# Window attention on 32-row and 32-column pieces of the matmul array, with layernorms over eight blocks at a time

## The chip, the cores and the metric

The kernel runs on one core of a Trainium2 chip. The metric is the device time of one execution in microseconds (us); shorter is better. The engines are TensorE (PE in the rows, its weight loads PEld), VectorE (DVE), ScalarE (ACT), GpSimd (POOL) and SyncE (SP).

## What is computed

A tower of one layer over 32 sequences of 512 tokens with 64 features, float32 throughout. Cut to what matters:

```python
h = W[x] + pe                                         # embedding rows, positions
xw = roll(layernorm(h), -64).reshape(-1, 128, 64)     # 128 windows ("blocks") of 128 tokens
q, k, v = split(xw @ qkv_weight.T + qkv_bias)         # 8 heads of 8 features
attn = softmax(q * 8**-0.5 @ k.T + bias[h] + mask)    # per window and head, 128 x 128
h = h + roll(attn @ v @ proj_weight.T + proj_bias, 64)
# then, on layernorm(h): graph-attention gates over 262144 edges and own loops,
# the best two of four experts weighted by a softmax, each gelu(x @ W1 + b1) @ W2 + b2
```

## The kernel before

Each engine runs a program written out by hand and waits on semaphores; nothing is reordered. The stages follow each other:

1. Sorting the edges by target on VectorE, while GpSimd fetches the embedding rows (L310).
2. The attention over 128 blocks, written as `attend(n)` on VectorE (L583), ScalarE (L855) and TensorE (L952), with `n` from -2 to 128. This is what the change rewrites. GpSimd meanwhile does three series of 128 indirect transfers: gathers for the second and the third level of a counting search (L316, L319) and scatters of gating rows (L325). VectorE does the counts between steps: `second_level` after steps 28 to 31, `third_level` after 58 and 59, `addresses` after 61 (L222, L647).
3. 2048 indirect gathers of 128 edges each on GpSimd (L333), with the softmax sums on VectorE and the experts on TensorE beside them, and a short end stage.

In step `n` the softmax of block n+1 stands beside the output of block n and the projection of block n-1. TensorE: input transpose (L955), scores of all eight heads against a key tile in which each head's copy of the keys is masked (`km`, 64 rows by 1024 columns, L962), eight transposes of the probabilities (L967), keys and queries (L973), values (L974), transpose for gating (L984), projection (L986), gating product (L990), eight output matmuls over all 128 rows and columns (L996). In those the value tile of a head has its 8 features and, 64 columns on, ones, so that the sum of the eight products holds the outputs in rows 0 to 63 and each head's denominators in rows 64 to 127. VectorE: reciprocal (L586), product with it (L591), eight instructions that add the bias to a head's scores and keep the least value (L600), the input layernorm's result (L581), the masked key tile (L608), residual sum (L624), statistics (L617 to L631), and small instructions of two reciprocal-root chains (`roots`), one for the layernorm ahead and one for that behind. ScalarE: exponentials (L852), copies of transposed probabilities (L867), and of xT, the values and the queries.

## Time and profile before

| | |
|---|---|
| median of three runs | 4200.29 us (4196.04 to 4200.62) |
| the profiled execution's own time | 4198.17 us |
| its span, first to last instruction | 4196.4 us |
| TensorE matmuls busy | 1299.4 us, 31% of the span |
| VectorE busy | 1834.0 us, 44% |
| ScalarE busy | 850.7 us, 20% |
| GpSimd busy | 2606.0 us, 62% |
| mean granted TensorE clock | 0.592 |

Shares over the span mix the stages: what a step of the attention costs is read within its stretch. In the rows of the trace a float32 matmul stands as two weight loads and two matmuls (two passes); a transpose as one of each. The chain that ended last lies to 49% on GpSimd, 23% on VectorE and 10% on TensorE.

### The profile page before, as it was taken

The page shows a single profiled execution, that of the slowest core. Times are in us where ns is not written, and L with a number is a line of the kernel's source. Part 1 is how long each engine was busy: PE and PEld are TensorE (multiplying, and loading weights), DVE is VectorE, ACT ScalarE, POOL GpSimd, SP SyncE. Part 2 cuts the span into 40 slices and gives each one's busy share as a digit, 9 for nine tenths or more (in the row PEclk, how much of TensorE's full clock was granted, in tenths as well). Part 3 has the DMA queues.
Part 4 walks back from the last instruction along what each step waited for, and adds up shares of the span by engine and source line. Part 5 has one row for each costly group of instructions (what it writes and reads, how often), then busy time and mean ns, then how long its engine had stood idle before and what let it go on. Part 6 is the DMA issues. An engine that isn't in the chain of part 4 may idle for free.

```text
span 4196.4 us, 25994 instructions
## 1 busy us (share of the span) xinstructions
PE 1299.4 (31%) x6519; PEld 961.5 (23%) x6519; DVE 1834.0 (44%) x6228; ACT 850.7 (20%) x2391; POOL 2606.0 (62%) x2695
## 2 busy tenths in 40 slices
PE   0022169989999121121121121122112112112000
PEld 0011057767787010110010010011011001001000
DVE  8999999989997111111121121121121112112157
ACT  0011047667775000000010010010000001001014
POOL 5630055565112777777777777777777777777573
PEclk6555589999998555555555555555555555555555
DMA  2000033000000111111111111111111111111223
GB/s 92 16 12 0 11 20 22 11 12 10 4 4 5 18 32 24 24 38 24 24 38 24 24 37 24 24 26 36 24 24 38 24 24 38 24 24 36 60 72 102
DMA packets 168426, 117.62 MB, mean 28 GB/s; under 512 B 82432, under 2 KB 159029, under 8 KB 167381
## 3 DMA queue, kind: packets, MB, share of 16 engines
q0 software_dynamic: 86112, 37.70, 7.7%
q1 hardware_dynamic: 82165, 78.27, 5.9%
q8 instruction: 53, 0.87, 0.1%
q14 instruction: 96, 0.79, 0.1%
HBM read 62.46 MB, written 53.33 MB: 28 GB/s over the span
## 4 chain that ended last, share of the span: by engine, by line
POOL 49%; DVE 23%; issue 17%; PE 10%; DMA 1%; ACT 0%; SPq 0%; DVEq 0%; POOLq 0%
POOL room L333 46%; DVE room L395 5%; DVE room L396 5%; PE bank L996 3%; PE four L962 3%; DVE attn_room L600 2%; POOL late L347 2%; DVE late L608 2%; PE four L967 1%; DVE rden L586 1%; PE bank L990 1%; DVE room L481 0%; DVE cnt_f L482 0%; PE bank L973 0%; POOL a_tab L325 0%
## 5 line engine op out<-in xcount | busy, mean ns | idle before, releaser
L333 POOL DMA_INDIRECT room<-node_rows,src_i x2048 | 1941.7, 948 | 624.0 <-issue 624.0
L688 DVE TENSOR_TENSOR lg<-room 128x256 f32<-128x256 f32 x32 | 13.6, 425 | 2110.3 <-DMA room<-node_rows,src_i 2110.3
L1020 PE MATMUL bank<-xT,w_sb 65*128 65x512 f32 x256 | 230.2, 1081 | 2009.0 <-ACT xT L889 2009.0
L1020 PEld LDWEIGHTS bank<-xT,w_sb 65*128 65x128 f32 x256 | 78.3, 321 | 2125.1 <-ACT xT L889 2023.5
L894 ACT ACTIVATE four<-ex 128x256 f32<-128x256 f32 x32 | 12.4, 387 | 2262.4 <-DVE ex L702 2262.4
L852 ACT ACTIVATE attn_room<-attn_room,nmin 128x128 f32<-128x128 f32 x1024 | 324.5, 392 | 36.3 <-DVE nmin L600 35.3
L325 POOL DMA_INDIRECT a_tab<-rows_sb,addr_i x128 | 123.0, 961 | 322.7 <-DVE rows_sb L589 238.2
L316 POOL DMA_INDIRECT room<-smp_tab,p_i x128 | 121.5, 950 | 319.8 <-DVEq L486 277.2
L996 PE MATMUL bank<-prT,late 128*128 128x128 f32 x2048 | 268.3, 285 | 0.0
L962 PE MATMUL four<-late,qT 128*128 128x512 f32 x512 | 248.2, 608 | 3.6 <-DVE late L608 3.1
L996 PEld LDWEIGHTS bank<-prT,late 128*128 128x128 f32 x2048 | 244.5, 196 | 3.9
L1027 PEld LDWEIGHTS four<-w_sb,attn_room 128*128 128x128 f32 x1024 | 220.8, 332 | 88.9 <-ACT attn_room L892 88.9
L1027 PE MATMUL four<-w_sb,attn_room 128*128 128x64 f32 x1024 | 226.0, 422 | 39.4 <-DVE eo L720 38.1
L310 POOL DMA_INDIRECT h_sb<-in_emb,tok_i x128 | 167.2, 1306 | 105.3 <-DMA h_sb<-in_emb,tok_i 55.3
L395 DVE TENSOR_TENSOR room<-room 128x512 f32<-128x512 f32 (+1 forms) x269 | 225.3, 837 | 11.4 <-ACT room L846 0.8
L600 DVE CUSTOM_DVE_ANT_0 attn_room<-rb_sb,four 128x128 f32<-128x128 f32 x1024 | 221.6, 274 | 5.0 <-PE four L962 4.7
L396 DVE TENSOR_TENSOR room<-room 128x512 f32<-128x512 f32 (+1 forms) x269 | 222.9, 829 | 0.0
L319 POOL DMA_INDIRECT room<-dst_tab,s_i x128 | 121.0, 946 | 90.7 <-DVE s_i L497 49.1
L867 ACT ACTIVATE prT<-four 128x512 f32<-128x512 f32 x256 | 139.0, 594 | 169.2 <-PE four L967 169.0
L608 DVE TENSOR_TENSOR late<-bank,hmask 64x1024 f32<-64x1024 f32 x128 | 154.6, 1208 | 1.5 <-PE bank L974 1.2
L347 POOL DMA_INDIRECT late<-scan_rows,end_i x128 | 128.4, 1003 | 41.9 <-issue 38.7
L967 PEld LDWEIGHTS four<-cst,attn_room 128*128 128x128 f32 x1024 | 119.9, 141 | 67.4 <-issue 66.8
(256 smaller groups left out, 2516.1 us busy)
## 6 DMA issues: line engine op xcount, KB each, us to landing
room<-node_rows,src_i POOLq DMA_INDIRECT x2048
scan_rows<-room SPq DMA_DIRECT2D x32, 768.0 KB, 4.8
expert_out<-eo SPq DMA_DIRECT2D x32, 512.0 KB, 3.0
room<-expert_out SPq DMA_DIRECT2D x16, 1024.0 KB, 5.8
a_tab<-xn_all SPq DMA_DIRECT2D x4, 1024.0 KB, 7.4
room<-a_tab SPq DMA_DIRECT2D x32, 128.0 KB
room<-in_edges SPq DMA_DIRECT2D x2, 1024.0 KB, 6.1
h_sb<-in_emb,tok_i POOLq DMA_INDIRECT x128, 2.4
```

The source lines that it names most:

```text
L310: gp.indirect_dma_start(h_sb[:, s * WIN + w, :], None, emb, bass.IndirectOffsetOnAxis(ap=tok_i[:, w, s:s + 1], axis=0)).then_inc(S["emb_ga ...
L333: gp.indirect_dma_start(nodes[:, c % 2, j, :], None, node_rows, bass.IndirectOffsetOnAxis(ap=src_i[:, c * C + j:c * C + j + 1], axis=0)).t ...
L347: gp.indirect_dma_start(end_rows[:, g % 2, b, :], None, scan_rows, bass.IndirectOffsetOnAxis(ap=end_i[:, at:at + 1], axis=0)).then_inc(end ...
L395: v.tensor_tensor(dst[0], src[0], src[1], ALU.min)
L396: return v.tensor_tensor(dst[1], src[0], src[1], ALU.max)
L600: last = v.tensor_tensor_reduce(out=ss[:, h, :], in0=rb_sb[:, mask, h, :], in1=s_ps[half][:, (h % 4) * P:(h % 4 + 1) * P], scale=1.0, scal ...
L608: v.tensor_tensor(km[0:D, :, :], bank_q[0:D, 0:P].rearrange("p (a k) -> p a k", a=1).to_broadcast([D, NH, P]), hmask[:, :].rearrange("p (h ...
L852: last = a.activation(pr[:, h, :], ss[:, h, :], ACT.Exp, bias=nmin[:, h:h + 1], scale=-1.0)
L962: t.matmul(s_ps[half], qT[:, :], km[:, 4 * half:4 * half + 4, :], start=True, stop=True).then_inc(S["s_mm"], 1)
L996: last = t.matmul(bank_o[:, 0:P], v_mat[n % 2][:, h, :], prT[:, h, :], start=h == 0, stop=h == NH - 1)
L1020: t.matmul(hid_ps[e % 2][:, :], w1_sb[:, e, :], xT2[:, :, :], start=True, stop=True).then_inc(S["hid_mm"], 1)
L1027: last = t.matmul(p_ps[e // 2][:, col:col + D], hh[:, e, k * P:(k + 1) * P], w2_sb[:, e, :], start=True, stop=True)
```

## The change

- Queries and keys are made in a spread layout: head h takes eight rows of the 32-row piece h mod 4, at 0 or 8 for h below or above 4. One matmul per piece (32 rows, 256 columns of two masked keys) gives the scores of two heads, each piece in a bank of its own. There are four instead of two, and VectorE waits for all four (`s_mm`).
- The outputs are eight matmuls with a value tile of 32 columns, four at the four 32-column places of the array (`outputs`), in two halves that add up. A ones column gives the denominators. VectorE copies the raw output (`o_raw`), TensorE picks 12 columns of denominators out of it (`den_mm`), VectorE takes their reciprocals (`rd8`) and spreads them (`rdx`), TensorE transposes them (`rdT_mm`), and VectorE multiplies (`oT`) at the start of the next step.
- The probabilities' transposes go to one bank, half by half; half 1 waits until ScalarE has copied half 0.
- The projection of block n-2 stands in step n; gating transposes and products come in pairs, on even and odd steps. There is one more step at each end.
- The layernorms no longer use the statistics instructions: for eight blocks at once, mean, centre, square, sum and scale are instructions of 512 columns, placed at five points `norms(n, k)` of a step, with one root chain for both layernorms.
- The counts move to steps 38, 82 and 84.

The diff, cut to its core; lines that are only removed are left out of the three `attend` functions.

```diff
-    LN = 8
-    LAST = 2 * LN
+    OCT = 8
+    LAST = 2 * OCT
+    SEL = 12
...
+        head_mask = cst[:, 4 * P + 4:4 * P + 6]
+        den_sel = cst[:, 4 * P + 8:4 * P + 8 + SEL]
...
+        qx = sb("qx", [P, P])
+        kx = sb("kx", [P, 2, P])
+        late = sb("late", [P, 2560])
+        v_room = [late[:, k * 272:(k + 1) * 272].rearrange("p (g x) -> p g x", g=2) for k in range(3)]
+        v_put = [room_k[:, :, 0:P].rearrange("p g (i c) -> p g i c", c=32)[:, :, :, 0:HD] for room_k in v_room]
+        v_tile = [late[:, k * 272:k * 272 + 2 * P].rearrange("p (h c) -> p h c", c=32) for k in range(3)]
+        o_raw = late[:, 816:816 + P]
+        rd8 = late[:, 944:944 + SEL]
+        rdx = late[:, 960:960 + P]
+        sq = late[:, 1088:1600].rearrange("p (w d) -> p w d", d=D)
...
+        score = [quarter[h % 4][:, h // 4 * P:(h // 4 + 1) * P] for h in range(NH)]
...
-        L2_STEP, L3_STEP, ADDR_STEP = 28, 58, 60
+        L2_STEP, L3_STEP, ADDR_STEP = 38, 82, 84
...
+            def ln_mean(k, o):
+                return v.tensor_reduce(ln_sum[:, k * OCT:(k + 1) * OCT], oct_of(h_sb, o), AX.X, ALU.add)
+            def ln_center(k, o):
+                return v.scalar_tensor_tensor(oct_of(xn_all, o), over_d(ln_sum[:, k * OCT:(k + 1) * OCT]), -1.0 / D, oct_of(h_sb, o), ALU.mult, ALU.add)
+            def ln_square(o):
+                return v.tensor_tensor(sq, oct_of(xn_all, o), oct_of(xn_all, o), ALU.mult)
+            def ln_spread(k):
+                return v.tensor_reduce(ln_var[:, k * OCT:(k + 1) * OCT], sq, AX.X, ALU.add)
+            def ln_apply(k, o):
+                return v.tensor_tensor(oct_of(xn_all, o), oct_of(xn_all, o), over_d(ln_y[:, k * OCT:(k + 1) * OCT]), ALU.mult)
+            def norms(n, k):
...
+                r, o1, o2 = n % OCT, n // OCT + 2, n // OCT - 1
+                come, gone = o1 < NB // OCT, o2 >= 0
+                if (r, k) == (0, 1) and come:
+                    after("pos", positions(o1 * OCT, OCT))
+                elif (r, k) == (0, 3) and come:
+                    need("pos")
+                    after("mean1", ln_mean(0, o1))
...
+                elif (r, k) == (2, 1) and gone:
+                    dve.wait_ge(S["resid_done"], (o2 + 1) * OCT)
+                    after("mean2", ln_mean(1, o2))
...
+                elif (r, k) == (7, 2) and come:
+                    need("root")
+                    ln_apply(0, o1).then_inc(S["xn_ready"], OCT)
+                elif (r, k) == (7, 4) and gone:
+                    need("root")
+                    ln_apply(1, o2).then_inc(S["xn2_ready"], OCT)
...
             def attend(n):
+                if 0 <= n - 2 < NB:
+                    dve.wait_ge(S["rdT_mm"], n - 1)
+                    dve.wait_ge(S["raw_ready"], n - 1)
+                    v.tensor_tensor(oT[:, :], o_raw, bank_y[:, 0:P], ALU.mult).then_inc(S["oT_ready"], 1)
+                norms(n, 0)
                 if 0 <= n + 1 < NB:
                     mask = (n + 1) % WIN // (WIN - 1)
+                    dve.wait_ge(S["s_mm"], n + 2)
                     for half in range(2):
                         if n >= 0:
                             dve.wait_ge(S["probs"], 2 * n + half + 1)
                         for h in range(4 * half, 4 * half + 4):
+                            last = v.tensor_tensor_reduce(out=ss[:, h, :], in0=rb_sb[:, mask, h, :], in1=score[h], scale=1.0,
                                                           scalar=3.0e38, op0=ALU.add, op1=ALU.min, accum_out=nmin[:, h:h + 1])
                         last.then_inc(S["nmin_ready"], 1)
+                        if half == 0:
+                            norms(n, 1)
+                if 0 <= n - 1 < NB:
+                    dve.wait_ge(S["o_mm"], n)
+                    if n > 1:
+                        dve.wait_ge(S["oT_ready"], n - 1)
+                    v.tensor_copy(o_raw, bank_o[:, 0:P]).then_inc(S["raw_ready"], 1)
+                norms(n, 2)
                 if n + 2 < NB:
+                    dve.wait_ge(S["kqv_mm"], n + 3)
+                    v.tensor_tensor(kx[:, :, :], bank_x[:, 0:P].rearrange("p (a k) -> p a k", a=1).to_broadcast([P, 2, P]),
+                                    wide(head_mask).to_broadcast([P, 2, P]), ALU.mult).then_inc(S["k_ready"], 1)
+                if 0 <= n - 2 < NB:
+                    dve.wait_ge(S["proj_mm"], n - 1)
+                    v.tensor_tensor(h_sb[:, n - 2, :], h_sb[:, n - 2, :], bank_y[:, P:P + D], ALU.add).then_inc(S["resid_done"], 1)
+                m = n - LAST - 1
+                if m >= 0 and m % 2 == 0 and m < NB - LAST:
+                    dve.wait_ge(S["gat_mm"], m + 2)
+                    v.tensor_copy(rows_sb[:, m:m + 2, :], bank_y[:, 448:448 + 2 * ROW].rearrange("p (w f) -> p w f", f=ROW)).then_inc(S["rows_ready"], 2)
+                norms(n, 3)
+                if 0 <= n - 1 < NB:
+                    dve.wait_ge(S["den_mm"], n)
+                    do(v.reciprocal(rd8, bank_y[:, 496:496 + SEL]))
+                norms(n, 4)
+                if 0 <= n - 1 < NB:
+                    v.tensor_copy(rdx.rearrange("p (i c) -> p i c", c=32)[:, :, 0:3 * HD].rearrange("p i (g d) -> p i g d", d=HD),
+                                  rd8.rearrange("p (g i a) -> p i g a", g=3, a=1).to_broadcast([P, 4, 3, HD])).then_inc(S["rdx_ready"], 1)
 
...
+            def turned(n, half):
+                act.wait_ge(S["pT_mm"], 2 * n + half + 1)
+                a.activation(prT[:, 4 * half:4 * half + 4, :], bank_t[:, :].rearrange("p (h k) -> p h k", h=4), ACT.Copy).then_inc(S["pT_ready"], 1)
             def attend(n):
+                m = n - LAST - 1
+                if m >= 0 and m % 2 == 0 and m < NB - LAST:
+                    act.wait_ge(S["xT2_mm"], m + 2)
+                    act.wait_ge(S["oT_ready"], n - 1)
+                    a.activation(xT2[0:D, m % WIN:m % WIN + 2, :], bank_y[0:D, 192:192 + 2 * P].rearrange("p (w k) -> p w k", k=P), ACT.Copy).then_inc(S["xT2_ready"], 2)
                 if 0 <= n < NB:
+                    if n:
+                        act.wait_ge(S["o_mm"], n)
+                    turned(n, 0)
                 if 0 <= n + 1 < NB:
                     exps(n + 1, 0)
+                if 0 <= n < NB:
+                    turned(n, 1)
+                if 0 <= n + 2 < NB:
+                    act.wait_ge(S["k_ready"], n + 3)
+                    if n >= -1:
+                        act.wait_ge(S["s_mm"], n + 2)
+                    a.activation(qx[:, :], bank_x[:, P:2 * P], ACT.Copy).then_inc(S["q_ready"], 1)
+                    a.activation(v_put[(n + 2) % 3], bank_x[:, 2 * P:2 * P + D].rearrange("p (g i d) -> p g i d", g=2, d=HD), ACT.Copy).then_inc(S["v_ready"], 1)
                 if 0 <= n + 1 < NB:
                     exps(n + 1, 1)
+                if n + 3 < NB:
+                    act.wait_ge(S["xT_mm"], n + 4)
+                    a.activation(xT[0:D, :], bank_x[0:D, 320:320 + P], ACT.Copy).then_inc(S["xT_ready"], 1)
+            for n in range(-3, NB):
...
+            def turn(n, half):
+                pe.wait_ge(S["probs"], 2 * n + half + 1)
+                if n or half:
+                    pe.wait_ge(S["pT_ready"], 2 * n + half)
+                for h in range(4 * half, 4 * half + 4):
+                    last = t.transpose(bank_t[:, (h % 4) * P:(h % 4 + 1) * P], pr[:, h, :], ident)
+                last.then_inc(S["pT_mm"], 1)
+            def outputs(n, half):
+                pe.wait_ge(S["pT_ready"], 2 * n + half + 1)
+                for h in range(4 * half, 4 * half + 4):
+                    part = slice(32 * (h % 4), 32 * (h % 4) + 32)
+                    last = t.matmul(bank_o[part, 0:P], v_tile[n % 3][:, h, :], prT[:, h, :], start=half == 0, stop=half == 1)
+                if half:
+                    last.then_inc(S["o_mm"], 1)
             def attend(n):
                 if 0 <= n + 1 < NB:
+                    pe.wait_ge(S["k_ready"], n + 2)
                     pe.wait_ge(S["q_ready"], n + 2)
                     if n >= 0:
                         pe.wait_ge(S["nmin_ready"], 2 * n + 2)
+                    for i in range(4):
+                        rows = slice(32 * i, 32 * i + 32)
+                        last = t.matmul(quarter[i][:, 0:2 * P], qx[rows, :], kx[rows, :, :], start=True, stop=True)
+                    last.then_inc(S["s_mm"], 1)
                 if 0 <= n < NB:
+                    turn(n, 0)
+                if 0 <= n + 2 < NB:
                     pe.wait_ge(S["xT_ready"], n + 3)
+                    for k in range(2):
+                        t.matmul(bank_x[:, k * P:(k + 1) * P], qkvw_sb[:, k * P:(k + 1) * P], xT[:, :], start=True, stop=True)
+                    t.matmul(bank_x[:, 2 * P:2 * P + D], xT[:, :], qkvw_sb[:, 2 * P:2 * P + D], start=True, stop=True).then_inc(S["kqv_mm"], 1)
+                if 0 <= n < NB:
+                    turn(n, 1)
+                m = n - LAST - 1
+                gat = m >= 0 and m % 2 == 0 and m < NB - LAST
+                if 0 <= n - 2 < NB:
+                    pe.wait_ge(S["oT_ready"], n - 1)
+                    if gat:
+                        pe.wait_ge(S["xT2_ready"], m + 2)
+                        for k in range(2):
+                            t.matmul(bank_y[:, 448 + k * ROW:448 + (k + 1) * ROW], xT2[0:D, m % WIN + k, :], wg_sb[:, :], start=True, stop=True).then_inc(S["gat_mm"], 1)
+                    t.matmul(bank_y[:, P:P + D], oT[:, :], projw_sb[:, :], start=True, stop=True).then_inc(S["proj_mm"], 1)
+                if n > 0:
+                    pe.wait_ge(S["raw_ready"], min(n, NB))
+                if 0 <= n < NB:
+                    pe.wait_ge(S["v_ready"], n + 1)
+                    outputs(n, 0)
+                if 0 <= n - 1 < NB:
                     if n > 1:
                         pe.wait_ge(S["resid_done"], n - 1)
+                    if gat:
+                        pe.wait_ge(S["rows_ready"], m + 2)
+                    t.matmul(bank_y[:, 496:496 + SEL], o_raw, den_sel, start=True, stop=True).then_inc(S["den_mm"], 1)
                 if 0 <= n < NB:
+                    outputs(n, 1)
+                if 0 <= n - 1 < NB:
+                    pe.wait_ge(S["rdx_ready"], n)
+                    m = n - LAST
+                    if m >= 0 and m % 2 == 0 and m < NB - LAST:
+                        pe.wait_ge(S["xn2_ready"], m // OCT * OCT + OCT)
+                        for k in range(2):
+                            t.transpose(bank_y[0:D, 192 + k * P:192 + (k + 1) * P], xn_all[:, m + k, :], ident).then_inc(S["xT2_mm"], 1)
+                    t.transpose(bank_y[:, 0:P], rdx, ident).then_inc(S["rdT_mm"], 1)
+                if n + 3 < NB:
+                    pe.wait_ge(S["xn_ready"], ((n + 3) // OCT + 1) * OCT)
+                    if n > -3:
+                        pe.wait_ge(S["v_ready"], n + 3)
+                    t.transpose(bank_x[0:D, 320:320 + P], xn_all[:, n + 3, :], ident).then_inc(S["xT_mm"], 1)
+            for n in range(-3, NB + 2):
```

One step on TensorE around block n, before. `four` holds scores and transposed probabilities, `bank` the four single banks, `late` the keys and values, `cst` the identity.

```order
L962 MATMUL four<-late,qT 128x512 [waits nmin_ready,q_ready,km_ready]
L962 MATMUL four<-late,qT 128x512
L967 MATMUL four<-cst,attn_room 128x128 [waits probs]
L967 MATMUL four<-cst,attn_room 128x128 x3
L967 MATMUL four<-cst,attn_room 128x128 [waits probs]
L967 MATMUL four<-cst,attn_room 128x128 x3
L973 MATMUL bank<-xT,qkvw_sb 128x128 [waits v_ready,xT_ready]
L974 MATMUL bank<-qkvw_sb,xT 128x64
L984 MATMUL bank<-cst,xn_all 64x128 [waits xT2_ready,xn2_ready,resid_done,oT_ready]
L986 MATMUL bank<-projw_sb,oT 128x64
L990 MATMUL bank<-wg_sb,xT 128x24 [waits xT2_ready]
L996 MATMUL bank<-prT,late 128x128 [waits pT_ready,v_ready]
```

The same in the changed kernel, from the projection of an even step to the next scores:

```order
L1046 MATMUL bank<-projw_sb,oT 128x64 [waits oT_ready]
L1015 MATMUL bank<-prT,late 32x128 [waits pT_ready,v_ready,raw_ready]
L1015 MATMUL bank<-prT,late 32x128 x3
L1057 MATMUL bank<-cst,late 128x12 [waits resid_done]
L1015 MATMUL bank<-prT,late 32x128 [waits pT_ready]
L1015 MATMUL bank<-prT,late 32x128 x3
L1066 MATMUL bank<-cst,xn_all 64x128 [waits xn2_ready,rdx_ready]
L1066 MATMUL bank<-cst,xn_all 64x128
L1067 MATMUL bank<-cst,late 128x128
L1072 MATMUL bank<-cst,xn_all 64x128 [waits v_ready,xn_ready]
L1027 MATMUL four<-kx,qx 128x256 [waits nmin_ready,q_ready,k_ready]
L1027 MATMUL four<-kx,qx 128x256 x3
```

The scores now stand behind the transpose that waits for `rdx_ready` (L1066), the outputs behind `raw_ready`, and the outputs' two halves have the denominators' matmul (L1057) between them.

The end of a step on VectorE before, from the reciprocal to the next step's first reduction (L600, an ISA instruction in these rows):

```order
L586 RECIPROCAL rden<-bank 64x128 [waits o_mm]
L589 COPY rows_sb<-bank 128x24 [waits gat_mm]
L591 TENSOR_TENSOR oT<-bank,rden 64x128 [waits dve_step]
L534 TENSOR_TENSOR root_t<-rstd 128x8 [waits dve_step]
L528 TENSOR_SCALAR mv<-mv 128x8 [waits dve_step]
L600 ISA attn_room,nmin<-rb_sb,four 128x128 [waits probs,s_mm]
```

And in the changed kernel, from the raw copy to the next step's first reduction (L646):

```order
L655 COPY late<-bank 128x128 [waits oT_ready,o_mm]
L659 TENSOR_TENSOR kx<-bank,cst 128x256 [waits kqv_mm]
L663 TENSOR_TENSOR h_sb<-h_sb,bank 128x64 [waits proj_mm]
L579 TENSOR_REDUCE ln_var<-late 128x8 [waits dve_step]
L671 RECIPROCAL late<-bank 128x12 [waits den_mm]
L674 COPY late<-late 128x4x24 [waits dve_step]
L637 TENSOR_TENSOR oT<-late,bank 128x128 [waits raw_ready,rdT_mm]
L646 ISA attn_room,nmin<-rb_sb,four 128x128 [waits probs,s_mm]
```

Between `rdx` (L674) and the reductions now stands the product oT, which waits for the transpose of that `rdx`; the reductions wait for scores that TensorE has behind the same transpose.

## Rows read from the trace of the kernel before

**Rows 1.** The page's slices: busy tenths of TensorE and VectorE in 40 equal slices.
```profile
PE   0022169989999121121121121122112112112000
...
DVE  8999999989997111111121121121121112112157
```

**Rows 2.** Source view of line L333, the long gather loop: duration ns, first and last start.
```profile
L333 POOL DMA_INDIRECT room<-node_rows,src_i x2048: 940/944/1156, 1373.2 to 3937.7; - x187
```

**Rows 3.** Source view of line L955, the input transposes, same columns.
```profile
L955 PE MATMUL bank<-cst,xn x128: 272/273/421, 557.5 to 1317.2; 128*64 128x128 f32 x128
```

**Rows 4.** Busy time by stretch: length, busy us of each engine, PEclk, DMA share, GB/s.
```profile
728.00:760.00 32.00, 22.69 (x114) 18.49 (x113) 31.56 (x90) 13.70 (x44) 0.00 (x0) 0.79 0.00 1
1100.00:1200.00 100.00, 100.00 (x662) 79.58 (x661) 98.03 (x528) 73.42 (x245) 19.14 (x20) 1.00 0.03 4
```

**Rows 5.** Chain of waits from 1100 to 1200 us, its shares by line.
```profile
by line: PE bank L996 34.2%; PE four L962 31.5%; PE four L967 15.4%; PE bank L990 5.6%; PE bank L973 3.8%; PE bank L986 2.9%; PE bank L974 2.9%; PE bank L955 2.0%; PE bank L984 1.9%
```

**Rows 6.** Timeline of one step: start us, length us, engine, line; TensorE and its weight loads.
```profile
1233.75 1.04 PE L967 MATMUL four<-cst,attn_room 128*128 128x128 f32 x8
...
1235.02 0.30 PEld L986 LDWEIGHTS bank<-projw_sb,oT 128*128 128x128 f32 x2
...
1235.39 0.29 PEld L990 LDWEIGHTS bank<-wg_sb,xT 64*128 64x128 f32 x2
...
1235.72 1.86 PEld L996 LDWEIGHTS bank<-prT,late 128*128 128x128 f32 x16
...
1237.50 0.12 PEld L955 LDWEIGHTS bank<-cst,xn 128*64 128x64 f32 x1
...
1237.71 1.88 PE L962 MATMUL four<-late,qT 128*128 128x512 f32 x4
...
1239.43 1.04 PE L967 MATMUL four<-cst,attn_room 128*128 128x128 f32 x8
```

**Rows 7.** Groups by form on VectorE (busy us, mean ns, idle before); source of L319.
```profile
L493 DVE TENSOR_REDUCE cnt_f<-room 128x32 f32<-128x2048 f32 x4 | 9.1, 2286 | 0.1
L492 DVE TENSOR_TENSOR room<-room,cst 128x2048 f32<-128x2048 f32 x4 | 9.0, 2258 | 0.0
...
L504 DVE TENSOR_TENSOR room<-room,cst 128x2048 f32<-128x2048 f32 x2 | 4.5, 2272 | 9.1 <-issue 9.1
...
L319 POOL DMA_INDIRECT room<-dst_tab,s_i x128: 940/944/1091, 763.3 to 925.0; - x128
```

**Rows 8.** Timeline of VectorE in a step with root instructions.
```profile
1165.44 0.27 DVE L600 CUSTOM_DVE_ANT_0 attn_room<-rb_sb,four 128x128 f32<-128x128 f32 x1
...
1167.11 0.30 DVE L581 TENSOR_SCALAR xn<-h_sb,mv,rstd 128x64 f32<-128x64 f32 x1
...
1167.49 1.21 DVE L608 TENSOR_TENSOR late<-bank,hmask 64x1024 f32<-64x1024 f32 x1
1168.62 0.22 DVE L537 SCALAR_TENSOR_TENSOR rstd<-root_t,rstd 128x8 f32<-128x8 f32 x2
```

**Rows 9.** Groups by form on VectorE.
```profile
L395 DVE TENSOR_TENSOR room<-room 128x512 f32<-128x512 f32 x196 | 135.7, 692 | 9.0 <-ACT room L846 0.8
...
L586 DVE RECIPROCAL rden<-bank 64x128 f32<-64x128 f32 x128 | 122.8, 959 | 10.4 <-PE bank L996 6.5
...
L813 DVE RECIPROCAL g<-g 128x40 f32<-128x40 f32 x2 | 0.8, 403 | 0.1
```

**Rows 10.** Timeline of ScalarE in the same step.
```profile
1165.58 1.09 ACT L867 ACTIVATE prT<-four 128x512 f32<-128x512 f32 x2 [1.41 <-PE four L967]
1166.55 1.27 ACT L852 ACTIVATE attn_room<-attn_room,nmin 128x128 f32<-128x128 f32 x4
```

**Rows 11.** Timeline of an early step, where TensorE waits for VectorE and VectorE for scores.
```profile
565.63 1.21 DVE L608 TENSOR_TENSOR late<-bank,hmask 64x1024 f32<-64x1024 f32 x1
...
566.90 1.98 PE L962 MATMUL four<-late,qT 128*128 128x512 f32 x4 [0.82 <-DVE late L608]
...
568.06 0.29 DVE L600 CUSTOM_DVE_ANT_0 attn_room<-rb_sb,four 128x128 f32<-128x128 f32 x1 [1.22 <-PE four L962]
```

285 lines of the change are left out of this document (102 added, 183 removed).

## Prediction

> **What bounds the kernel now.** The first view is the page's slices: TensorE and VectorE are both full for a fifth of the span and nearly idle for the last two thirds [rows 1]. The page gives the line for the long stretch: 2048 indirect loads on GpSimd, one after another, from 1373.2 to 3937.7 us [rows 2]. The change leaves them alone, so they start earlier or later with whatever is ahead of them. What is ahead is the attention: its first input transpose starts at 557.5 and its 128th at 1317.1 [rows 3], so 127 steps take 759.6 us.
>
> The second view is busy time by stretch. From 1100 to 1200 us TensorE is busy for all of the 100 us and VectorE for 98.03, ScalarE for 73, and the granted clock is 1.00 (2.4 GHz) [rows 4]. The chain of waits over that stretch lies on TensorE alone [rows 5], and the transposes of one step (1233.75) come back after 5.68 us (1239.43) [rows 6]. So both engines bound a step. Over the whole stage, six bundles of counting work stand between steps (four of 2.26 + 2.29 us, two about as long) and one wait of 9.1 us [rows 7], together 36.4: (759.6 - 36.4) / 127 = **5.69 us per step now**.
>
> **What the change takes away.** TensorE: the scores are 2 matmuls of 512 columns over 128 rows, each of two passes (x4), 1.71 us at 0.43 a pass; the outputs are 8 matmuls, 16 passes in 1.78 us, 0.11 each (from the first load, 1235.72, to the next line's, 1237.50) [rows 6]. VectorE: the masked key tile of 1024 columns (next instruction after 1.13 us [rows 8]) becomes one of 256, and the reciprocal of 128 columns (0.96) becomes one of 12. Here a VectorE instruction takes 1.04 ns a column, and the next one starts 0.08 before its end [rows 8, 9] (0.27 at 128, 1.21 at 1024): 512 columns cost 0.61, the new key tile 0.33. The reciprocal costs 6.3 ns a column between 40 and 128 columns [rows 9], so 12 columns take 0.23.
>
> VectorE's new step, from its first score-plus-bias reduction: eight of them 1.67 [rows 8]; copy of the raw output 0.20; key tile 0.33; residual 0.13; gating rows 0.11 every second step; reciprocal 0.23; its spreading 0.17; product oT 0.20. The layernorms are, per eight blocks, eleven instructions of 512 columns (6.7) and twelve small ones at 0.08, 0.96 a step. Sum 3.9, where it is 98% of 5.69 now. ScalarE: two copies of 0.49 (0.97 to the line behind), eight exponentials of 0.29 and four small copies of 0.1 to 0.18, 3.9 [rows 10]. By work alone a step could take 4 us. I don't forecast that, because of the order.
>
> **The loop that sets the step.** The order of the changed VectorE program ends a step with rdx, and TensorE's transpose of rdx, behind which the next scores are queued, waits for it. VectorE's next step then waits for those scores. So each step goes once round: reductions, raw copy, outputs, den, outputs, transposes, scores, reductions; nothing in it overlaps the next round. With the start of the first reduction as zero:
>
> (a) To the raw copy: 1.67, plus 0.61 where a layernorm instruction stands between the halves (steps 0 to 3 of eight), plus 0.27 for the copy and 0.06 to TensorE (the key tile ends at 566.84, TensorE starts at 566.90) [rows 8, 11]: 2.61, or 2.00.
>
> (b) TensorE then does outputs, den, outputs. The price of a change between pieces and the whole array is read at the one 64-row matmul of today: from the first load of L986 (1235.02) to that of L996 (1235.72) are 0.70 us with four loads of 0.11, so two changes cost 0.26 on the loads [rows 6]. In a chain I charge 0.10 after the last column, and the next load (0.11) uncovered. The Trainium skill ("TensorEngine Tiling (Array Packing)", Key Properties) says that changing the tiling mode drains the engine; the trace agrees with those 0.26 us.
> How far pieces overlap no row shows. Below: all four side by side, the two passes of one. Above: none, eight passes. I take five: a piece's second pass cannot start before its first is through, every row of the trace starts in program order, and the next piece's first pass comes behind that second one, so passes pair up as 1, 2, 2, 2, 1. That is nearer to the upper end, as all rows of today, where no matmul starts before the columns of the one ahead are through. Outputs of one half: load 0.03, 5 x 0.107, change 0.10, together 0.67. den: two loads 0.22, columns 0.02, change 0.10. So (b) = 0.67 + 0.34 + 0.67 = 1.68.
>
> (c) Transposes of rdx and of the input, 0.11 each (eight end after 1.04 [rows 6], the last one's length of 0.27 included), last columns 0.11, change 0.10: 0.43; on even steps two more, 0.65.
>
> (d) Scores: load 0.11, five passes of 256 columns at 0.213 (half of 0.43) 1.07, then 0.20 until VectorE starts. The 0.20: today 566.90 to 568.06 is 1.16, of which load and two passes are 0.96 [rows 11]. Together 1.38. Today VectorE starts after half of the scores; the change lets it wait for all four pieces.
>
> Even steps: 2.61 + 1.68 + 0.65 + 1.38 = 6.32 (steps 0, 2), 5.71 (4, 6). Odd steps have the two gating matmuls of 64 rows: TensorE has transposed half 0 at 0.70, waits for ScalarE's copy (0.60, since two at a distance of 0.49 last 1.09 [rows 10]) until 1.30, transposes half 1 to 1.74, and with the gating pair (0.11 + 0.10 + 0.44 + 0.12) and the projection (0.37) it is at the outputs at 2.88, later than (a): 2.88 + 1.68 + 0.43 + 1.38 = 6.37. In step 7 a layernorm instruction stands between reciprocal and rdx, which ends at 5.1: 6.9. Mean (2 x 6.32 + 2 x 5.71 + 3 x 6.37 + 6.9) / 8 = **6.25 us per step**.
>
> **The sum.** (6.25 - 5.69) x 128 = +72. In some 33 steps at both ends there is no gating pair or only one layernorm: -10. The wait of 9.1 before the third count goes, since its gathers take 163 us, 763.3 to the end of the one that starts at 925.0 [rows 7] and now have 40 steps of 6: -9. VectorE idles 0.06 + 0.43 + 1.38 - 0.20, some 1.6, ahead of its first reduction, and each of the six counts fills that: -10. One more step of a short kind, a layernorm of eight blocks ahead of the loop and one behind: +7. GpSimd's scatters (128 x 1.27 = 163 us, by the same row) start at step 85 and have 43 steps, so only the last sixteen remain at the end, as now: 0. Total +50. The profiled execution took 4198.2 us, 2 under the median: 4248 against it, **4250 us** as a median.
>
> **Rivals.**
> Full overlap (0.28). Scores in 0.43 make (d) 0.74, outputs in 0.21 make (b) 1.02; then VectorE's own work up to rdx decides: steps 5.5, 5.35, 4.7, 6.0, mean 5.30; -0.39 x 128 - 9 = 4141. Nothing in the trace speaks for it, as it has no two pieces side by side. The Trainium skill ("TensorE: Matmul & The Clock Gate", Measured speedup vs the span model) has 3.07x for four row pieces; as an estimate by that page the scores take 1.71 / 3.07 = 0.56 and the time is near 4155. The same page keeps matmuls in program order, on which my five passes rest.
> No overlap (0.13): the pieces are there but run one by one. (d) + 0.64, (b) + 0.64: 7.5 a step, 4250 + 160 = 4410. For it: the way all rows of today run.
> The clock (0.03). In the stretch with counts TensorE was busy for 22.69 of 32 us and the clock fell to 0.79 on average [rows 4]. In my step it is busy for 5.7 of 6.25. If it fell all the same, TensorE's own 5.7 would be 11.4 a step, and the time near 4900.
> Changes of 32-column pieces for free (within my case): (b) loses 0.3, some 4212.
> The sign turns where a step takes 5.88, that is where the loop is 0.37 shorter than I have it. The side opposite to my forecast is thus full overlap, and it decides from scores in 0.7 us instead of 1.07.
>
> **How the numbers follow.** My case has 0.56 (own range 4205 to 4300), full overlap 0.28 (4120 to 4185), none 0.13, clock 0.03. The 80% range goes from 4130 to 4330 and leaves out no overlap, the clock and thin ends. A measurement of this kernel can tell 0.2%, 8 us: faster 0.30, same 0.06, slower 0.64.
>
> **What would show it.** Starts of the first score matmul 6.2 us apart (5.3 in the rival, 7.5 in the other); the eight score records spread over 0.86 us (five passes), 0.2 or 1.5; VectorE busy for under two thirds of the stage and idle, released by TensorE's scores, for some 1.6 us in each step; the clock 1.00; the 2048 gathers as long as now. I am wrong if TensorE starts scores before rdx of the same step is there, or if a wait outside the loop, on ScalarE above all, ends last.

## The result, and the profile after

The changed kernel takes **4172.65 us** (median of four runs, 4171.74 to 4181.47), the one before beside it 4200.36 us (4196.04 to 4200.62). The ratio is 0.9941, 95% interval 0.9924 to 0.9958: faster by 0.6%, where slower by 1.2% was forecast. The profiled execution has a span of 4169.9 us, for 4196.4 before.

The long gather loop, source view (answers to [rows 2]), and the score matmuls, source view with what waited for them:

```profile
L339 POOL DMA_INDIRECT room<-node_rows,src_i x2048: 940/944/1147, 1346.9 to 3910.8; - x187
...
L1027 PE MATMUL four<-kx,qx x1024: 374/478/792, 562.9 to 1295.6; 32*128 32x256 f32 x171
...
  DVE attn_room L646: 60.5, 110
```

The gathers start 26.3 us earlier than in [rows 2] and take as long (2563.9 us for 2564.5). So the whole gain lies ahead of them, in the attention.

Busy time by stretch of the changed kernel, and over the attention stage (the columns of [rows 4]), and then the stage of the kernel before:

```profile
1100.00:1200.00 100.00, 89.18 (x808) 64.36 (x806) 71.91 (x441) 71.82 (x231) 65.15 (x66) 0.88 0.04 5
562.00:1296.00 734.00, 632.98 (x5891) 450.60 (x5892) 548.70 (x3211) 527.17 (x1706) 344.87 (x355) 0.91 0.12 12
```
```profile
562.00:1317.00 755.00, 724.24 (x4710) 576.47 (x4710) 724.55 (x3737) 531.05 (x1743) 337.23 (x355) 0.98 0.12 12
```

No engine is full any more: TensorE 89% and VectorE 72%, where [rows 4] has 100% and 98%. The granted clock is 0.91 for 0.98.

One round of the loop, timeline of TensorE and of VectorE in an even step (n mod 8 = 6):

```profile
1161.62 0.43 PE L1015 MATMUL bank<-prT,late 128*32 128x128 f32 x8
1162.16 0.39 PE L1057 MATMUL bank<-cst,late 128*128 128x12 f32 x2
1162.48 0.42 PE L1015 MATMUL bank<-prT,late 128*32 128x128 f32 x8
1163.21 0.41 PE L1066 MATMUL bank<-cst,xn_all 128*64 128x128 f32 x2 [0.30 <-DVE late L674]
1163.45 0.27 PE L1067 MATMUL bank<-cst,late 128*128 128x128 f32 x1
1163.56 0.27 PE L1072 MATMUL bank<-cst,xn_all 128*64 128x128 f32 x1
1163.77 0.71 PE L1027 MATMUL four<-kx,qx 32*128 32x256 f32 x8
1164.41 0.44 PE L1008 MATMUL bank<-cst,attn_room 128*128 128x128 f32 x2
```
```profile
1159.52 0.29 DVE L646 CUSTOM_DVE_ANT_0 attn_room<-rb_sb,four 128x128 f32<-128x128 f32 x1 [0.41 <-PE four L1027]
...
1161.28 0.28 DVE L655 COPY late<-bank 128x128 f32<-128x128 f32 x1
...
1161.57 0.41 DVE L659 TENSOR_TENSOR kx<-bank,cst 128x256 f32<-128x256 f32 x1
1161.90 0.21 DVE L663 TENSOR_TENSOR h_sb<-h_sb,bank 128x64 f32<-128x64 f32 x1
...
1162.59 0.23 DVE L671 RECIPROCAL late<-bank 128x12 f32<-128x12 f32 x1 [0.40 <-PE bank L1057]
...
1162.95 0.20 DVE L674 COPY late<-late 128x96 f32<-128x96 f32 x1
...
1164.55 0.29 DVE L646 CUSTOM_DVE_ANT_0 attn_room<-rb_sb,four 128x128 f32<-128x128 f32 x1 [0.41 <-PE four L1027]
```

In such a step the loop is the forecast one at its start and its end, and another in the middle: reductions (L646), raw copy (L655), then on VectorE itself key tile (L659) and residual sum (L663), den (L1057), reciprocal (L671), rdx (L674), transposes (L1066 to L1072), scores (L1027), reductions; it comes round after 5.03 us. The outputs (L1015) are not in it. Their first half starts at 1161.62 beside the key tile, and den starts at 1162.16, 0.05 after the residual sum ends; their second half runs beside the reciprocal, and TensorE then waits 0.30 for rdx. The source view of the residual sum has under who waited for it:

```profile
  PEld bank L1057: 45.8, 126
```

So den's weight load waited for it in 126 of 128 steps. In odd steps the chain that ended last does not even pass through the reductions. Lines of the critical chain, 1100 to 1122 us:

```profile
1104.98 0.64 PE four L1027 x8
1105.62 0.60 PE bank L1008 x4
...
1106.31 0.60 ACT prT L904
...
1107.05 0.63 PE bank L1008 x4
1107.68 0.55 PE bank L1045 x4
1108.23 0.38 PE bank L1046 x2
...
1108.77 0.21 DVE rows_sb L667
...
1109.12 0.38 PE bank L1057 x2
```

Behind the scores come the transposes of half 0, ScalarE's copy of them, those of half 1, the gating products (L1045), the projection (L1046), VectorE's residual sum and gating rows (L667), for which den waits; from den on the chain is as in even steps, and in step 7 of eight a layernorm instruction stands in it before rdx.

The last link of the even step is short: from the scores to the first reduction are 0.78 us. A narrow window of TensorE's timeline, 1163.72 to 1163.79, then the loads of the scores:

```profile
1163.77 0.50 PE L1027 MATMUL four<-kx,qx 32*128 32x256 f32 x4
```
```profile
1163.77 0.31 PEld L1027 LDWEIGHTS four<-kx,qx 32*128 32x128 f32 x8 [0.20 <-issue]
```

Four score matmuls have started within 20 ns. The other four start at 1164.09 to 1164.11, and the next line (L1008) at 1164.41. The 0.32 between the two groups are one weight load (0.11) and one pass of 256 columns (0.21), and behind the second group stand another 0.21 and 0.11 to the next line. Eight passes of 256 columns take the time of two.

In steps 17 to 111, without those that hold counts, the steps of n mod 8 = 0 to 7, read from the first score loads at full clock, take 5.39, 5.51, 5.39, 5.54, 4.86, 5.55, 5.10 and 6.17 us, mean 5.44. With the stretches at 1.2 GHz, 24 of them and 120 us between 600 and 1290 us, the mean is **5.58 us**.

### The profile page after: what moved, and what is told of

Read it like the earlier page. It is cut to its first block, busy times and chain, and to the rows that moved or that the text cites. A ratio compares the mean times of both kernels' runs of the same rounds, so it can differ in the third digit from the quotient of the medians.

```text
span 4169.9 us, 28161 instructions
## 1 busy us (share of the span) xinstructions
PE 1200.4 (29%) x7671; PEld 830.1 (20%) x7671; DVE 1653.0 (40%) x5650; ACT 841.0 (20%) x2335; POOL 2613.2 (63%) x2695
## 4 chain that ended last, share of the span: by engine, by line
POOL 49%; DVE 21%; issue 18%; PE 10%; ACT 1%; DMA 1%; SPq 0%; DVEq 0%; ACTq 0%; POOLq 0%
POOL room L339 47%; DVE room L401 5%; DVE room L402 5%; PE bank L1008 3%; PE four L1027 2%; POOL late L353 2%; DVE attn_room L646 2%; ACT prT L904 1%; PE bank L1045 1%; PE bank L1057 1%; PE bank L1067 1%; PE bank L1046 1%; DVE late L674 1%; DVE late L671 1%; PE bank L1066 1%
## 5 line engine op out<-in xcount | busy, mean ns | idle before, releaser
L646 DVE CUSTOM_DVE_ANT_0 attn_room<-rb_sb,four 128x128 f32<-128x128 f32 x1024 | 229.4, 282 | 60.5 <-PE four L1027 60.5
L1008 PE MATMUL bank<-cst,attn_room 128*128 128x128 f32 x1024 | 184.9, 309 | 32.4 <-ACT prT L904 32.4
L904 ACT ACTIVATE prT<-bank 128x512 f32<-128x512 f32 x256 | 150.7, 589 | 129.9 <-PE bank L1008 129.6
L1008 PEld LDWEIGHTS bank<-cst,attn_room 128*128 128x128 f32 x1024 | 123.3, 156 | 92.8 <-issue 89.9
L759 DVE TENSOR_TENSOR_SCAN room<-ex,room,four 128x64 f32<-128x64 f32 x496 | 132.5, 350 | 4.5
L985 PE MATMUL four<-cst,room 128*128 128x128 f32 x112 | 27.3, 426 | 337.8 <-DVEq L429 185.3
L1015 PE MATMUL bank<-prT,late 128*32 128x128 f32 x2048 | 111.9, 291 | 16.9 <-DVE late L655 16.4
```

Source lines behind the costliest of these rows:

```text
L646: last = v.tensor_tensor_reduce(out=ss[:, h, :], in0=rb_sb[:, mask, h, :], in1=score[h], scale=1.0, scalar=3.0e38, op0=ALU.add, op1=ALU.mi ...
L759: last = v.tensor_tensor_scan(rows[:, :, col], ex[:, :, h], planes[f][:, :, h], old[:, col:col + 1] if c else 0.0, ALU.mult, ALU.add)
L904: a.activation(prT[:, 4 * half:4 * half + 4, :], bank_t[:, :].rearrange("p (h k) -> p h k", h=4), ACT.Copy).then_inc(S["pT_ready"], 1)
L1008: last = t.transpose(bank_t[:, (h % 4) * P:(h % 4 + 1) * P], pr[:, h, :], ident)
```

## The experiments

The theory after the result: pieces on different rows, or on different columns, run side by side, so the loop is 0.6 us shorter than forecast. A loop of waits, and no engine, sets the step, and the clock takes 0.14 us of it. The rivals: the passes pair up as forecast and the gain is from elsewhere; TensorE's own work sets the step. Ratios are to the kernel before, measured beside each experiment (4196.35 to 4197.53 us), with 95% intervals. Two variants whose intervals overlap are told apart by their steps in the trace, not by their time alone.

**Four scores on one piece.** `e1_one_piece`:

```diff
-                        rows = slice(32 * i, 32 * i + 32)
+                        rows = slice(0, 32)
```

> The changed kernel, with the four score matmuls of a step all put on the same 32 rows of the array (the outputs are then not the reference's: all heads score with the first piece of q and k); their count, their columns and their banks stay. Theory (pieces on different rows run side by side, eight passes take the time of two): the pieces now go one behind the other, 6 passes x 0.213 us = 1.28 us more in every step at full clock, in the loop that sets the step, so from the score weight load to the first reduction 2.0 us for 0.78, and about 110 x 1.28 + some slowing by the clock = +140 to +170 us against the changed kernel, so 4310 to 4345 us. Rival (the prediction's five passes per four pieces, with the gain over it from elsewhere): three passes more, +0.64 us a step, 4245 us. Second rival (scores are covered): within 20 us of 4173.

4613.13 us, 1.0993 (1.0971 to 1.1015). The direction was right; the size was not.

**The same over all rows.** `e8_full_rows`, with `rows = slice(0, P)`:

> The changed kernel, with each of the four score matmuls of a step over all 128 rows of the array for its own 32 (the outputs are then not the reference's: each head pair scores with the sum over all pieces); eight passes of 256 columns as in e1_one_piece, one behind the other, but with the whole array in each. Theory (e1_one_piece lost 1.28 us a step to the passes, and the rest of its 440 us, some 300, to the clock, which stood at 0.58 to 0.62 between 500 and 1300 us though TensorE was busy 97% of the time, because of what its passes of 32 rows are): the clock stands at 0.95 to 1.00 here as in the kernel before, the step is 5.4 + 1.3 = 6.7 us, and the time 4173 + 110 x (6.7 - 5.58) = 4290 to 4310 us. Rival (passes one behind the other cost that much in whatever rows, for instance through the length of the loop): near 4613 us again, at a clock of 0.6.

4296.41 us, 1.0236 (1.0216 to 1.0257), inside the theory's range. TensorE's timeline around the scores, of `e1_one_piece` and then of `e8_full_rows`:

```profile
1163.59 3.23 PE L1027 MATMUL four<-kx,qx 32*128 32x256 f32 x8
1166.75 1.11 PE L1008 MATMUL bank<-cst,attn_room 128*128 128x128 f32 x4
```
```profile
1166.90 1.89 PE L1027 MATMUL four<-kx,qx 128*128 128x256 f32 x8
1168.63 0.60 PE L1008 MATMUL bank<-cst,attn_room 128*128 128x128 f32 x4
```

At full clock the eight passes start 0.21 apart and need 1.73 us, for 0.64 in the changed kernel with the change of mode in it. The first reduction comes 2.04 us after the first load (1166.79 to 1168.83), for 0.78: 1.26 more, where the six passes come to 1.28. The step grows by less, from 5.44 to 6.45 at full clock (6.7 was expected), as the load now starts 0.20 earlier, under the transpose ahead of it. In `e1_one_piece` the passes of 32 rows start 0.32 and 0.22 apart at full clock, and then the clock falls within them, and they stand 0.43 apart. The two kernels issue as many passes of as many columns. Their stages in the busy view, `e1_one_piece` first:

```profile
562.00:1732.00 1170.00, 1135.75 (x5889) 846.54 (x5890) 560.36 (x3211) 533.00 (x1706) 342.26 (x355) 0.60 0.08 8
```
```profile
562.00:1425.00 863.00, 749.22 (x5889) 596.47 (x5889) 544.81 (x3212) 528.62 (x1706) 341.39 (x355) 0.94 0.11 10
```

TensorE is busy for 97% of the one stage at a clock of 0.60, and for 87% of the other at 0.94. So 317 of the 440 us that `e1_one_piece` loses are the difference between passes of 32 and of 128 rows. By an estimate some 26 of them are the uncovered load and the change of mode, 0.20 a step over 128 steps; the rest goes with the clock. Whether the clock falls for the rows in use or for the mode of the array, these two runs do not separate.

**Four outputs on one column piece.** `e7_one_column`, from the third step on (start and stop are set for one sum of eight):

```diff
-                    part = slice(32 * (h % 4), 32 * (h % 4) + 32)
+                    part = slice(32 * (h % 4), 32 * (h % 4) + 32) if n < 2 else slice(0, 32)
```

> The changed kernel, with the four output matmuls of a half all put on the same 32 columns of the array, from the third step on (the outputs are then not the reference's: the heads' results are added up in one piece). Theory (pieces on different columns run side by side as well, and both halves lie in the loop raw copy, outputs, den, outputs, transpose): a half takes eight passes of 128 columns for two, 6 x 0.053 = 0.32 us more at full clock, 0.64 us a step, about +70 us at 110 steps: 4240 us. Rival (column pieces do not run side by side; what the trace shows as side by side is how ends are modelled): within 10 us of 4173.

4242.45 us, 1.0110 (1.0089 to 1.0130). A half takes 1.06 us, for 0.43 above:

```profile
1165.14 1.06 PE L1015 MATMUL bank<-prT,late 128*32 128x128 f32 x8
1166.13 0.39 PE L1057 MATMUL bank<-cst,late 128*128 128x12 f32 x2
```

Columns overlap like rows: six passes of 0.107 less in a half. At full clock the step is 6.17 us for 5.44. The expected time was met by two errors that cancel: a pass of 128 columns was taken at 0.053, half of what it is, so that a half grows by 0.63 us and not by 0.32, and both halves were taken to lie in the loop. They did not: of the 1.26 a step 0.73 come through, once den no longer waits for the residual sum nor TensorE for rdx. The clock is also higher than in the change, 0.98 for 0.91 from 700 to 1300 us.

**Work for TensorE where it waits.** `e6b_filler`:

```diff
                 if 0 <= n < NB:
                     outputs(n, 1)
+                    if 0 < n < NB - 2:
+                        for k in range(4):
+                            t.transpose(quarter[3][:, 256:384], ident, ident)
```

> The changed kernel, with four transposes of the identity, into PSUM columns that nobody reads, put on TensorE in each step where it waits for VectorE's rdx (four more instructions, no more waits). Theory (the granted clock falls in this stage because TensorE idles there more than it did before, and the fall costs some 0.14 us a step): the granted clock of 700 to 1300 us goes from 0.88-0.93 to over 0.96, and the time falls by up to 15 us, less what the four transposes delay: they end 4 x 0.06-0.11 us behind the outputs, about when the wait ends; so 4160 to 4175 us. Rival (the clock is not what costs, or the transposes lie in the loop): slower by up to 0.2-0.4 us a step, 4195 to 4215 us.

4173.75 us, 0.9945 (0.9928 to 0.9961). The clock of 700 to 1300 us goes from 0.91 to 0.95, not over 0.96, and its stretches at 1.2 GHz from 120 to 61 us. Steps 0 to 5 of eight grow by 0.11 to 0.21 us at full clock, and the one cancels the other. With less idle time on TensorE the clock is higher here, and time filled inside the loop gives nothing back.

**Opening the loop.** Four edits, alone and together. A: VectorE's raw copy to the start of its step, into one of two buffers. B: the scores ahead of the transposes of rdx, and the product oT behind the first half of the reductions. B also takes ScalarE's copy of `xT2`, which the change has at the start of its step, behind the exponentials. Of TensorE's transposes B moves those of rdx and of the gating pair; that of the next input (L1072) stays ahead of the scores. C: `outputs(n, 1)` ahead of den. D: that copy ahead of the exponentials again, now behind the copy of half 0. A alone is `e2_raw_first`:

```diff
             def attend(n):
+                if 0 <= n - 1 < NB:
+                    dve.wait_ge(S["o_mm"], n)
+                    v.tensor_copy(o_raws[(n - 1) % 2], bank_o[:, 0:P]).then_inc(S["raw_ready"], 1)
```

> The changed kernel, with VectorE's copy of the raw outputs at the start of its step, ahead of the reductions, into one of two buffers; nothing else is moved. Theory (the reductions lie in the loop twice: between the scores and the raw copy, and through it before the outputs): the loop from the raw copy over the outputs to rdx no longer waits for the reductions, and what is left is bounded by the order of TensorE, whose outputs wait for the transposes of the probabilities made from the same reductions; 0.1 to 0.25 us less in each step, 4145 to 4162 us. Rival (VectorE is at the place late: the copy of 0.28 us then delays the reductions by as much): 0.1 to 0.3 us more in a step, 4185 to 4205 us.

4163.31 us, 0.9916 (0.9900 to 0.9933): some 9 us less than the changed kernel, 1 us outside what was expected, and the two intervals overlap. Steps 0, 2, 4 and 6 fall by 0.1 to 0.24, steps 1, 3 and 5 stay at 5.5 and step 7 at 6.2: their chain goes over ScalarE's copy and the gating products, and the raw copy is not in it. B alone is `e3_scores_first`; on TensorE:

```diff
                 if 0 <= n < NB:
                     turn(n, 0)
+                if 0 <= n - 2 < NB:
+                    pe.wait_ge(S["rdx_ready"], n - 1)
...
+                    t.transpose(bank_y[:, 0:P], rdx, ident).then_inc(S["rdT_mm"], 1)
```

> The part of e4_both that e2_raw_first has not: TensorE issues the scores ahead of the transposes of rdx and of the input, which go behind the first half's transposes in the next step, and VectorE's product oT goes behind the first half's reductions. Theory (the wait for rdx goes out of the loop; e4_both's 21 us against the changed kernel are this and the 9 us of e2_raw_first, and its odd steps have the same wait for ScalarE's copy): even steps 5.0 us, odd ones near 5.9, the mean 5.5, 4150 to 4168 us. Rival (only both together open the loop): 4170 us or more.

4165.11 us, 0.9921 (0.9906 to 0.9936). Even steps are at 4.4 to 5.0 us, odd ones at 5.93, worse than the 5.51 of the change. The interval overlaps with that of the change too. Both together are `e4_both`:

> The changed kernel with its loop of waits opened in two places: VectorE takes the raw outputs at the start of its step, into one of two buffers, and TensorE issues the scores ahead of the transposes of rdx and of the input, which go into the next step behind the first half's transposes of the probabilities; VectorE's product oT goes behind the first half's reductions. Theory (what sets the step is the loop reductions, raw copy, outputs, den, outputs, rdx wait, transposes, scores, reductions, and no engine is full: TensorE 89%, VectorE 67 to 72% between 1100 and 1300 us): the step falls from 5.58 to 4.6-4.9 us, 110 steps, so 75 to 110 us less: 4065 to 4100 us. Rival (TensorE's own work of some 5 us a step sets it, as its 89% busy says): at most 0.4 us a step, 4130 us or more. Second rival: the clock falls further as TensorE idles, and 4130 to 4180 us remain.

4151.52 us, 0.9887 (0.9871 to 0.9904): less than expected, and inside the ranges of both rivals. One reason stands in its odd steps, TensorE's timeline:

```profile
1174.28 0.63 PE L1011 MATMUL bank<-cst,attn_room 128*128 128x128 f32 x4
1175.70 0.59 PE L1056 MATMUL bank<-wg_sb,xT 64*128 64x24 f32 x4 [0.80 <-ACT xT L920]
1176.23 0.44 PE L1057 MATMUL bank<-projw_sb,oT 128*128 128x64 f32 x2
1176.59 0.42 PE L1018 MATMUL bank<-prT,late 128*32 128x128 f32 x8
1177.18 0.36 PE L1068 MATMUL bank<-cst,late 128*128 128x12 f32 x2 [0.17 <-DVE rows_sb L670]
```

My B had put the transposes of `xT2` later and with them ScalarE's copy, behind four exponentials; TensorE waits 0.80 us for it, with all that is queued behind. The other is the clock, the second rival: at full clock the mean step falls by 0.20 us, with the stretches at 1.2 GHz (136 us of them from 600 to 1290 us, for 120) by 0.08. D removes that (`e13_copy_first`), C takes the outputs out from behind den (`e5_both_den_last`), `e9_open_all` has both. D, against `e4_both`:

```diff
+                m = n - LAST - 1
+                if m >= 0 and m % 2 == 0 and m < NB - LAST:
...
+                    a.activation(xT2[0:D, m % WIN:m % WIN + 2, :], bank_y[0:D, 192:192 + 2 * P].rearrange("p (w k) -> p w k", k=P), ACT.Copy).then_inc(S["xT2_ready"], 2)
                 if 0 <= n + 1 < NB:
                     exps(n + 1, 0)
```

> The kernel of e4_both, with two places more: ScalarE's copy of the turned xT2 goes ahead of the exponentials of the next block for behind them, and TensorE puts the second half of the outputs ahead of den. Theory (e4_both has even steps of 4.3 to 4.8 us but odd ones of 5.93, as TensorE waits 0.9 us there for that copy, between 1174.7 and 1175.6 us, and then den waits for the rows): odd steps fall to 4.9 to 5.3 us, the mean from 5.48 to 4.9-5.1 with the slower clock, and the time to 4090 to 4120 us, from 4151.5. Rival (VectorE's or ScalarE's own order takes the place in odd steps): within 15 us of 4151.

> The kernel of e4_both with the second half of the outputs ahead of den alone; e9_open_all without ScalarE's copy moved. Theory (in e4_both's odd steps den waits for the rows and the outputs stand behind it; that is gone here, the wait for ScalarE's copy stays): odd steps from 5.93 to 5.3-5.6 us, 4120 to 4140 us. Rival (the copy was all): 4151 us, as e4_both.

> The kernel of e4_both with ScalarE's copy of xT2 ahead of the exponentials alone; e9_open_all without the outputs moved. Theory (TensorE's 0.9 us wait in odd steps goes, but den still waits for the rows ahead of the outputs): odd steps from 5.93 to 5.1-5.4 us, 4105 to 4130 us. Rival (den's wait for the rows decides in odd steps): within 8 us of 4151.

| kernel | edits | us | ratio | mean even / odd step at full clock |
|---|---|---|---|---|
| the changed kernel | none | 4172.65 | 0.9941 (0.9924 to 0.9958) | 5.19 / 5.69 |
| `e4_both` | A, B | 4151.52 | 0.9887 (0.9871 to 0.9904) | 4.54 / 5.94 |
| `e5_both_den_last` | A, B, C | 4116.99 | 0.9807 (0.9792 to 0.9822) | 4.66 / 5.49 |
| `e9_open_all` | A, B, C, D | 4086.53 | 0.9738 (0.9722 to 0.9754) | 4.66 / 4.96 |
| `e13_copy_first` | A, B, D | 4081.22 | 0.9725 (0.9710 to 0.9740) | 4.54 / 5.10 |

D alone is worth 70 us on `e4_both`, more than the 20 to 45 expected; C is worth 35 us without D, and with it nothing: `e9_open_all` is 5 us above `e13_copy_first`, with intervals that overlap. `e5_both_den_last` and `e9_open_all` end 3 us below what was expected of them. `e13_copy_first` in the busy view of its stage:

```profile
562.00:1208.00 646.00, 586.95 (x5887) 433.81 (x5887) 539.17 (x3209) 512.03 (x1705) 343.81 (x357) 0.95 0.14 14
```

The same instructions as in the change take 646 us for 734 (A, B and D together are worth 91 us), TensorE is busy for 91% of the stage for 86%, and the clock is 0.95 for 0.91. With less waiting part of the clock comes back too.

**Where the layernorms stand.** `e10_norms_early`:

```diff
-                if (r, k) == (0, 1) and come:
+                if (r, k) == (0, 0) and come:
...
-                elif (r, k) == (7, 4) and gone:
+                elif (r, k) == (7, 3) and gone:
```

> The changed kernel, with the layernorm instructions that stand between the two halves of the reductions in steps 0 to 3 of eight (some 0.68 us each) put ahead of the reductions, where VectorE waits some 1.4 us for the scores, and the last one of step 7 (0.68 us, between the reciprocal and rdx) put ahead of the reciprocal. Same instructions, same number. Theory (between the halves they lie in the loop, ahead of the scores they are hidden): steps 0 to 3 fall from 5.39-5.54 to about 4.9 us, step 7 from 6.17 to 5.5-5.9, the mean by 0.25 to 0.35 us, the time by 27 to 38 us: 4135 to 4146 us. Rival (TensorE's own order bounds the step at odd n, where it has the gather rows' six passes more: steps 1, 3, 5 and 7 stay): 4155 to 4165 us.

4135.61 us, 0.9851 (0.9835 to 0.9867), 37 us less than the change by the place of five instructions in eight steps. At full clock the mean step falls by 0.23 us; the rest of the 37 comes with fewer stretches at 1.2 GHz (101 us for 120). Steps 0 and 2 fall to 4.86 and 4.80, step 7 to 5.51; steps 1 and 3 stay at 5.51 and 5.54, so the rival is right for these. The same on `e9_open_all`, `e11_open_norms`:

> The kernel of e9_open_all with the layernorm instructions moved as in e10_norms_early: those of steps 0 to 3 ahead of the reductions, the last of step 7 ahead of the reciprocal. Theory (with the loop open, VectorE no longer decides in most steps: in e9_open_all odd steps are 4.95 and even ones 4.5 to 4.9 us whatever layernorm stands there, TensorE is 92.6% busy): only step 0 (4.89) and 4 (4.73) can still gain, under 0.1 us a step on average, 4076 to 4088 us against 4086.5. Rival (the gains of the two edits add up as they did one by one, 37 us in e10_norms_early): 4050 us.

4093.87 us, 0.9759 (0.9746 to 0.9773): 7 us slower than `e9_open_all`, which neither theory had. The intervals overlap, the runs do not. Steps 1 and 3 grow from 4.95 to 5.29, step 2 from 4.50 to 4.73. In `e9_open_all` VectorE waits for scores (L1030) for 0.2 us in all from 1100 to 1200 us, for 8.7 in the changed kernel: the place ahead of the reductions is no longer idle. That work put there delays them follows from the order; no run tests it apart.

## Why the prediction was wrong

The step that failed is the price of four pieces in (b) and (d): **five passes per four pieces**. Measured are two: load 0.11, two passes of 0.21 and 0.11 to the next line make the 0.64 us of the scores. "Nothing in the trace speaks for it" was true of full overlap, but it held for five passes too. The argument, that a piece's second pass waits for its first and that everything starts in program order, takes for granted that the two passes of a piece follow each other in that order. The records show four starts within 20 ns, then four more 0.32 us behind; which pass of which piece each is they do not name. No row of the trace had two pieces side by side, and from there one of two sizes was taken as likeliest by its nearness to rows that could not show either. The rival of full overlap came nearer: (d) 0.74 (measured 0.78), VectorE's own work up to rdx deciding (den waits for its residual sum), mean step 5.30 (5.44 at full clock). Its 4141 us are 32 too low, 18 of them the clock, which it left at 1.00 too.

A second step failed, and the time does not show it: the **path** of (b). The forecast puts both halves of the outputs in the loop, and the trace has neither there.

The Trainium skill ("TensorE: Matmul & The Clock Gate", Measured speedup vs the span model) gives 3.07x for four row pieces, and the prediction's estimate by that was 0.56 us for the scores and 4155 us. Here eight passes over all rows take 1.73 us and the four pieces 0.64, 2.7x with the uncovered load and the change of mode in it.

Point by point, for the even step above (n mod 8 = 6), with its forecast in brackets:

- (a) first reduction to the outputs: 1159.52 to 1161.62, 2.10 us (2.00). Right.
- (b) outputs, den, outputs to the transposes: 1161.62 to 1163.21, 1.59 us (1.68). The number is right by luck. The outputs' halves are shorter than forecast, but key tile and residual sum (to den, 0.54), den (0.43), reciprocal and rdx (0.62 to the transposes) fill the time in their place.
- (c) transposes to the scores: 0.56 us (0.65). Near.
- (d) scores to the first reduction: 0.78 us (1.38). This is the miss, 0.60 of the 0.68 by which the round is shorter.
- Odd steps: 5.51 for 6.37, step 7 6.17 for 6.9; the forecast that ScalarE's copy and the gating pair make the odd steps the longer ones was right, as the chain above and the steps of 5.51 that no edit of VectorE moved show. What they hold back is the gating rows and with them den, not the outputs.
- The clock. I had the change leave it at 1.00. It falls to 0.91 over the stage, 0.14 us a step, 18 us in all. It was a rival at 0.03 with all or nothing as its price; a part of it came in.
- The wait of 9.1 us before the third count is gone, as forecast. That VectorE's idle time fills the counts was wrong: from score load to score load, the two groups of steps with counts (four and five) take 40.0 and 40.6 us, 30.4 above nine steps of 5.58, where the bundles took 27.3 before.

The terms again with what was measured: (5.58 - 5.69) x 128 = -14; ends -7 for -10 (the first 18 steps take 91.7 us and the last 14 80.3, where 32 of 5.58 take 178.6); the wait -9; counts +3 for -10; one more step +7 (not measured by itself): -20 us. The spans of the two profiled executions differ by 26.5, so some 6 us stay open.

The sign was set to turn where a step takes 5.88 us, from scores in 0.7 us instead of 1.07. The step is 5.58 and the scores' two passes take 0.43, so the result lies on that side for the reason given there. With the scores one behind the other, all else as in the change and the clock at 0.94, it is slower than before by 2.4% (`e8_full_rows`).

Open: why the clock falls for passes of 32 rows one by one and hardly for passes of 128 rows, though the engine is busier with the former, and whether it is the rows or the mode; and what the layernorms over eight blocks are worth in themselves, since only their place was tried.

## What to carry to other kernels

Where a change brings a form that no row shows, and the sign hangs on how it overlaps, the two bounds are two cases: no middle value is likeliest by being a middle. When work leaves two full engines, look for the loop of waits that is left and for what stands in it without need: here an opened loop (91 us) and the place of five layernorm instructions (37 us) were each worth more than the change itself (28 us), and one copy at a wrong place in ScalarE's order took 70 of those 91 us. An idle place is idle only as long as the loop stays as it is.

## What the runs showed of the hardware

- Four float32 matmuls on four 32-row pieces, or on four 32-column pieces, start their first passes within 20 ns of each other, and their second passes likewise. With 256 columns it is 0.64 us for 1.73 from the first start to the next line's; with 128 the group's length in the timeline is 0.43 for 1.06.
- Where the scores follow a transpose in another mode, their first load starts 0.20 us behind that transpose's start (1163.56 to 1163.77), and nothing of it is hidden; over all rows the load lies under the transpose (matmul 1166.90 behind 1166.79).
- The granted clock does not follow TensorE's busy share alone: 0.60 at 97% busy in `e1_one_piece`, 0.94 at 87% in `e8_full_rows`, 0.98 at 96% before the change.
